# A graph network with two residual norms: the last stage runs block by block, with the two vector weight matrices multiplied once

## The edit

`groups_up_to(b)` bounds how many groups can belong to blocks 0 to b (84 for block 0, 85 for 1 and 2, then one more for each up to 92 for block 9), and `turn_agg(b)` waits for that many adds. The transposes and the copy of block 0 move into the last step of the edge loop. ScalarE's last `take_sums` moves behind the softplus of block 1. The product of the vector part of W1 with that of W2 is made once, ahead of the edge loop, so that `mixed` writes the finished vector part, for block b, straight into bank 4 + b % 2, next to the place of the scalar part; it waits until VectorE has added block b-2 from that bank. The square root and reciprocal of all blocks become, for each block, a logarithm and an exponential on ScalarE (`scale_of`); each block is normalised and stored as soon as it has them.

```diff
+        def groups_up_to(b):
+            return min(G, (E + (b + 1) * (GSZ - 1)) // GSZ)
 # ScalarE, end of the step of the edge loop
+                if left == 0:
+                    copy_agg(0)
+            def copy_agg(b):
+                act.wait_ge(s["agg_turned"], b + 1)
+                if b == 0:
+                    act.wait_ge(s["w_ready"], T)
+                if b >= 2:
+                    act.wait_ge(s["s_ready"], b - 1)
+                for u in range(2):
+                    act.activation(agg_t[:, b % 2, 4 * u:4 * u + 4, :],
+                                   ps[:, u, :].rearrange("p (m n) -> p m n", m=4), ACT.Copy).then_inc(s["agg_copied"], 1)
 # ScalarE, last stage
             take_sums(SG - 1, 0)
-            take_sums(SG - 1, 1)
-            copy_agg(0)
+            def scale_of(b):
+                act.wait_ge(s["z_step"], 4 * b + 4)
+                act.activation(rstd[:, 1, b:b + 1], mv[:, b, 1:2], ACT.Ln, bias=eps).then_inc(s["scale_ready"], 1)
+                act.wait_ge(s["scale_ready"], 2 * b + 1)
+                act.activation(rstd[:, 2, b:b + 1], rstd[:, 1, b:b + 1], ACT.Exp, scale=-0.5).then_inc(s["scale_ready"], 1)
             for b in range(NB):
                 if b + 1 < NB:
                     copy_agg(b + 1)
                 act.wait_ge(s["s_ready"], b + 1)
...
-                act.activation(sv[:, b % 2, 1:4, :], pb[:, 1:4, :], ACT.Copy).then_inc(s["v_copied"], 1)
...
-            act.wait_ge(s["var_ready"], 2)
-            act.activation(rstd[:, 1, :], rstd[:, 0, :], ACT.Sqrt).then_inc(s["std_ready"], 1)
+                if b == 1:
+                    take_sums(SG - 1, 1)
+                if b >= 2:
+                    scale_of(b - 2)
+            for b in range(NB - 2, NB):
+                scale_of(b)
 # VectorE, ahead of the edge loop
+            dve.wait_ge(s["w1_turned"], 1)
+            v.tensor_copy(W1_turned[:, :, :], ps[:, 4, 0:2 * P].rearrange("p (j f) -> p j f", j=2)
+                          ).then_inc(s["w12_step"], 1)
...
+            dve.wait_ge(s["w12_ready"], 1)
+            v.tensor_copy(W1[:, 1, :, :], ps[:, 5, 0:2 * P].rearrange("p (j f) -> p j f", j=2)
+                          ).then_inc(s["w12_step"], 1)
 # VectorE, last stage
-            for b in range(NB + 1):
+            def normalize(b):
+                dve.wait_ge(s["scale_ready"], 2 * b + 2)
+                v.tensor_scalar(X[:, b, :], X[:, b, :], mv[:, b, 0:1], rstd[:, 2, b:b + 1], ALU.subtract, ALU.mult
+                                ).then_inc(s["out_ready"], 1)
+            for b in range(NB + 2):
                 if b < NB:
                     softplus(b)
-                if b >= 1:
+                if 1 <= b <= NB:
                     residual(b - 1)
-            ...
+                if b >= 2:
+                    normalize(b - 2)
 # TensorE
+            def turn_agg(b):
+                pe.wait_ge(s["agg_added"], 16 * groups_up_to(b))
+                if b == 0:
+                    pe.wait_ge(s["hid_full"], SG)
+                else:
+                    pe.wait_ge(s["agg_copied"], 2 * b)
...
+            def mixed(b):
+                pe.wait_ge(s["agg_copied"], 2 * b + 2)
+                if b == 0:
+                    pe.wait_ge(s["sums_taken"], G - 1)
+                else:
+                    atleast(pe, s["sv_ready"], b - 1)
+                    atleast(pe, s["z_step"], 4 * (b - 2) + 2 if b >= 2 else 0)
+                a = agg_t[:, b % 2, :, :]
+                mm(ps[:, 2 + b % 2, 0:P], W1[:, 0, 0, :], a[:, 0, :], start=True, stop=False)
+                mm(ps[:, 2 + b % 2, 0:P], W1[:, 0, 1, :], a[:, 1, :], start=False, stop=True).then_inc(s["s_ready"], 1)
+                for i in range(3):
+                    for j in range(2):
+                        mm(ps[:, 4 + b % 2, P + i * P:2 * P + i * P], a[:, 2 + 3 * j + i, :], W1[:, 1, j, :],
+                           start=(j == 0), stop=(j == 1))
+            def project(b):
+                pe.wait_ge(s["sv_ready"], b + 1)
+                mm(ps[:, 4 + b % 2, 0:P], sv[:, b % 2, :], W2[:, 0, :], start=True, stop=True).then_inc(s["o_ready"], 1)
 # in the last step of the edge loop, before its fourth tile
+                    if k == 3 and left == 0:
+                        turn_agg(0)
 # after the edge loop
-            pe.wait_ge(s["agg_added"], 16 * G)
-            turn_agg(0)
-            for b in range(NB + 1):
+            mixed(0)
+            turn_agg(1)
+            for b in range(1, NB + 1):
+                if b < NB:
+                    mixed(b)
                 if b + 1 < NB:
                     turn_agg(b + 1)
-                if b < NB:
-                    mix(b)
-                if b >= 1:
-                    project(b - 1)
+                project(b - 1)
```

More of the change, by code:

```diff
@@ L137, in gnn_resnorm @@
         rstd = sb("rstd", [P, 3, NB])
+        eps = rstd[:, 0, 0:1]
         gather_idx = sb("gather_idx", [P, 2, KT], I32)
@@ L271, in gnn_resnorm @@
         assert 4 * T * REC + 8 * NA <= 8 * NB * D
+        W1_turned = at(R_G + 4 * T * REC + 8 * NA, "W1_turned", [P, 2, P])
+        assert 4 * T * REC + 8 * NA + 8 * P <= 8 * NB * D
         half_agg = NB * NA // 2
@@ L278, in gnn_resnorm @@
         agg_t = at(R_HT, "agg_t", [P, 2, 8, P])
-        sv = at(R_HT + 8192, "sv", [P, 2, 4, P])
+        sv = at(R_HT + 8192, "sv", [P, 2, P])
         s_tmp = at(R_HT + 12288, "s_tmp", [P, 2, 3, P])
@@ L286, in gnn_resnorm @@
             "edge_weights_loaded", "raw_loaded", "raw_own_loaded", "bias_loaded", "w_hi", "w_split", "pads_written",
-            "consts_made", "zeroed", "rounded", "sort_step", "src_raised", "dst_raised", "counts_ready", "blocks_known", "totals_ready",
+            "consts_made", "zeroed", "eps_made", "rounded", "sort_step", "src_raised", "dst_raised", "counts_ready", "blocks_known", "totals_ready",
             "rec_padded", "edge_copied", "norm_sq",
@@ L296, in gnn_resnorm @@
             "va_ready", "edges_summed", "agg_added", "sums_taken", "agg_zeroed", "filter_prep", "idx_copied",
-            "agg_turned", "agg_copied", "s_ready", "s_step", "v_copied", "sv_ready", "o_ready",
-            "z_step", "out_ready", "written")}
+            "agg_turned", "agg_copied", "s_ready", "s_step", "sv_ready", "o_ready",
+            "w1_turned", "w12_step", "w12_ready", "z_step", "scale_ready", "out_ready", "written")}
         gathered = [[sem(f"gathered_{h}_{k}") for k in range(KT)] for h in range(2)]
@@ L791, in _ @@
             take_sums(SG - 1, 0)
-            take_sums(SG - 1, 1)
[L795 to L801, removed]
-            copy_agg(0)
+            act.wait_ge(s["eps_made"], 1)
+            def scale_of(b):
[3 more added lines that the diff above has]
+                act.activation(rstd[:, 2, b:b + 1], rstd[:, 1, b:b + 1], ACT.Exp, scale=-0.5).then_inc(s["scale_ready"], 1)
             for b in range(NB):
@@ L808, in _ @@
                 if b >= 2:
-                    act.wait_ge(s["o_ready"], b - 1)
                     act.wait_ge(s["sv_ready"], b - 1)
-                pb = ps[:, 2 + b % 2, :].rearrange("p (m n) -> p m n", m=4)
-                act.activation(s_tmp[:, b % 2, 0, :], pb[:, 0, :], ACT.Abs).then_inc(s["s_step"], 1)
-                act.activation(sv[:, b % 2, 1:4, :], pb[:, 1:4, :], ACT.Copy).then_inc(s["v_copied"], 1)
+                act.activation(s_tmp[:, b % 2, 0, :], ps[:, 2 + b % 2, 0:P], ACT.Abs).then_inc(s["s_step"], 1)
                 act.wait_ge(s["s_step"], 3 * b + 1)
@@ L1045, in _ @@
             step(v.reciprocal(rstd[:, 2, :], rstd[:, 1, :]))
+            v.memset(eps, LN_EPS).then_inc(s["eps_made"], 1)
             for b in range(NB):
@@ L1142, in softplus @@
                 dve.wait_ge(s["s_step"], 3 * b + 3)
-                dve.wait_ge(s["v_copied"], b + 1)
                 if b >= 2:
                     dve.wait_ge(s["o_ready"], b - 1)
-                v.scalar_tensor_tensor(out=sv[:, b % 2, 0, :], in0=ps[:, 2 + b % 2, 0:P], scalar=0.0,
+                v.scalar_tensor_tensor(out=sv[:, b % 2, :], in0=ps[:, 2 + b % 2, 0:P], scalar=0.0,
                                        in1=s_tmp[:, b % 2, 2, :], op0=ALU.max, op1=ALU.add).then_inc(s["sv_ready"], 1)
@@ L1151, in residual @@
                 po = ps[:, 4 + b % 2, :]
-                n = b * 4
+                n = 4 * b
                 v.tensor_tensor(X[:, b, 0:P], X[:, b, 0:P], po[:, 0:P], ALU.add).then_inc(s["z_step"], 1)
@@ L1399, in sums @@
                    ).then_inc(s["edges_summed"], 1)
+            ag = agg[:, :].rearrange("p (b m f) -> p b m f", b=NB, m=8)
+            def turn_agg(b):
[4 more added lines that the diff above has]
+                    pe.wait_ge(s["agg_copied"], 2 * b)
+                for m in range(8):
+                    last = nc.tensor.transpose(ps[:, m // 4, (m % 4) * P:(m % 4 + 1) * P], ag[:, b, m, :], ident[:, :])
+                last.then_inc(s["agg_turned"], 1)
+            def mixed(b):
[15 more added lines that the diff above has]
```

(17 more changed lines are left out.)

## The program it belongs to

```python
agg = jax.ops.segment_sum(x_ij, idx_i, num_segments=n)         # 8 sums of 128 channels for each node
S = agg[:, :2 * F] @ (W1_s / np.sqrt(2 * F))
V = jnp.einsum('nmi,mc->nci', agg[:, 2 * F:8 * F].reshape(n, 2 * F, 3), W1_v) / np.sqrt(2 * F)
S = shifted_softplus(S)
S = S @ (W2_s / np.sqrt(C))
V = jnp.einsum('nci,cd->ndi', V, W2_v) / np.sqrt(C)
return jnp.concatenate([S, V.reshape(n, 3 * C)], axis=1)
...
x = _layernorm(x + _L0_gnn_ref(...), axis=-1)
x = _layernorm(x + _L1_gnn_ref(...), axis=-1)      # _layernorm(x): (x - mean) / sqrt(var + 1e-5)
```

## The kernel as it stood

| what | us |
|---|---|
| median of 3 runs (lowest, highest) | 1267.11 (1266.54, 1268.2) |
| the profiled execution | 1266.41 |
| its span in the profile | 1264.7 |
| TensorE, VectorE, ScalarE, GpSimd busy | 1130.8, 895.0, 751.6, 600.6 |
| ScalarE's last two copies of sums (L749) begin at | 1195.74 and 1200.93 |
| the last accumulating DMA ends, and the first transposes of the last stage begin | 1211.1 and 1211.17 |
| the last matmuls of W1 (`mix` of the tenth block) end | 1249.5 |
| the ten normalisations (L1171), from and to | 1255.31 to 1259.96 |
| end of the span, after the last store | 1264.7 |

### One profiled run, no edit

How to read it: one execution, slowest core, us unless ns; L and a number is a source line. 1 busy time by engine, 2 the same in 40 slices (tenths; PEclk the granted TensorE clock), 3 DMA queues, 4 the chain that set the end, 5 groups by cost and what they waited for, 6 DMA issues and landing times.

```text
span 1264.7 us, 21985 instructions
## 1 busy us (share of the span) xinstructions
PE 1130.8 (89%) x4534; PEld 717.3 (57%) x4535; DVE 895.0 (71%) x2266; ACT 751.6 (59%) x1730; POOL 600.6 (47%) x605
## 2 busy tenths in 40 slices
PE   1888788888889999999977999999999999999865
PEld 0555544444458778778864555555555555555454
DVE  9999976666534422233368899998999899998615
ACT  3455555566551211130047988898888888898634
POOL 2677778783000000000016777776777777777400
PEclk9998999999999999999988999999999999999978
DMA  6221111110001110011054777777877878777712
GB/s 250 63 65 16 12 13 11 11 12 5 0 1 35 42 34 2 1 42 28 23 208 117 187 185 180 184 183 184 185 187 176 190 187 182 185 181 188 144 34 82
DMA packets 49789, 126.92 MB, mean 100 GB/s; under 512 B 10125, under 2 KB 16597, under 8 KB 49485
## 3 DMA queue, kind: packets, MB, share of 16 engines
q0 software_dynamic: 33408, 99.40, 34.9%
q1 hardware_dynamic: 16330, 26.85, 6.3%
HBM read 66.88 MB, written 10.92 MB: 62 GB/s over the span
## 4 chain that ended last, share of the span: by engine, by line
PE 44%; DMA 15%; DVE 15%; issue 12%; POOL 7%; ACT 3%; DVEq 1%; POOLq 1%; ACTq 0%
DMA agg<-sums_sb 15%; PE ps L1309 11%; PE ps L1198 9%; PE ps L1267 7%; DVE spread L924 5%; POOL hid L518 3%; DVE oh_dst L985 3%; PE ps L1397 3%; PE ps L1398 3%; PE ps L1384 2%; POOL rows L473 2%; DVE oh_own L983 2%; PE ps L1217 2%; POOL rec_f L510 2%; PE ps L1273 2%
## 5 line engine op out<-in xcount | busy, mean ns | idle before, releaser
L473 POOL DMA_INDIRECT rows<-node_rows,gather_idx x184 | 195.2, 1061 | 74.9 <-POOL gather_idx L468 36.7
L1384 PE MATMUL ps<-WF,hid 128*128 128x512 f32 x552 | 193.9, 460 | 0.0
L1398 PE MATMUL ps<-msg,hot 128*128 128x512 f32 x368 | 187.8, 592 | 0.0
L1397 PE MATMUL ps<-msg,hot 128*128 128x512 f32 x368 | 187.6, 591 | 0.0
L742 ACT ACTIVATE msg<-msg,rec 128x128 f32<-128x128 f32 x552 | 179.2, 388 | 3.6 <-DVE msg L1109 3.4
L644 ACT ACTIVATE AT_r<-ps 128x512 f32 (+1 forms) x276 | 125.3, 527 | 87.7 <-PE ps L1273 87.7
L522 POOL MEMSET agg<- 128x5120 f32 x1 | 4.4, 4366 | 342.0 <-PE ps L1198 342.0
L1267 PE MATMUL ps<-oh_dst,oh_own 128*128 128x512 bf16 x552 | 116.4, 347 | 35.7 <-DVE oh_dst L985 24.3
L1309 PE MATMUL ps<-GN,AT_r 128*128 128x512 f32 x600 | 143.2, 393 | 3.4 <-DVE GN L907 3.4
L486 POOL DMA_DIRECT2D agg<-sums_sb x92 | 91.6, 996 | 88.7 <-DMA agg<-sums_sb 78.3
L459 POOL DMA_INDIRECT edge_slots<-erec_b,row_i x96 | 118.3, 1232 | 29.2 <-issue 29.2
(11 more groups left out here) (215 smaller groups left out, 2104.8 us busy)
## 6 DMA issues: line engine op xcount, KB each, us to landing
agg<-sums_sb POOLq DMA_DIRECT2D x92, 512.0 KB, 4.7
x_in<-in_x SPq DMA_DIRECT2D x18, 256.0 KB, 3.5
raw<-in_L_gnn_Ws_neigh SPq DMA_DIRECT2D x3, 1024.0 KB, 6.9
edge_slots<-pads SPq DMA_DIRECT2D x8, 368.0 KB, 10.0
rec<-edge_slots SPq DMA_DIRECT2D x1, 2944.0 KB, 9.6
rows<-node_rows,gather_idx POOLq DMA_INDIRECT x184, 3.7
node_rows<-TAB SPq DMA_DIRECT2D x10, 256.0 KB, 2.6
out<-X SPq DMA_DIRECT2D x9, 256.0 KB
```

The source lines that it names most:

```text
L473: pool.indirect_dma_start(out=rows[:, h, k, :], out_offset=None, in_=table[:, :], in_offset=bass.IndirectOffsetOnAxis(ap=gather_idx[:, h, ...
L1384: last = mm(ps[:, 2 + k % 2, :], hid[:, h, h_part, k * P:(k + 1) * P], WF[:, w_part, :, :], start=False, stop=(j == 2))
L1397: mm(ps[:, bank, :], own, msg[:, k, M_SA:M_SA + 4, :], start=first, stop=last_k)
L1398: mm(ps[:, bank + 1, :], own, msg[:, k, M_SA + 4:M_ALL, :], start=first, stop=last_k).then_inc(s["edges_summed"], 1)
```

## Forecast, written ahead of the run

A ring through three engines, about 6.0 us a lap, was to bound the last stage: seven laps from 1205 to 1247, then 10.5 and 3, 1263.5 on the metric with 0.5 for the product; up to 10 for the clock gave 1272 (1261 to 1282).

## On the chip

The kernel now needs 1.1% more time.

| what | before | after |
|---|---|---|
| median, us (runs, lowest to highest), timed side by side | 1267.65 (4, 1266.54 to 1269.35) | 1281.12 (4, 1277.03 to 1285.62) |
| ratio, 95% interval | | 1.0106 (1.0067 to 1.0145) |
| span of the profiled execution | 1264.7 | 1281.0 |
| last edge matmul ends | 1197.6 | 1204.6 |
| from there (before: from the first transposes, 1211.1) to the end | 53.6 | 76.4 |

The kernel became slower by 1.1%. The last stage does begin 6.5 us sooner on its own axis (1204.6 against 1211.1), but it takes 22.8 us more, and 22.8 - 6.5 is the 16.3 us between the spans. The edge matmuls themselves end 7.0 us later; 0.9 of it is the eight transposes of block 0 that now stand among them.

What follows compares the result with a forecast made beforehand.

Steps and rivals of the forecast that it cites:

- The ring: Last stage: copy, softplus and additions, `mixed`, transposes and hand-overs wait in a circle, about 6.0 us a lap against 3.5.
- the weights' product: Ahead of the edge loop: multiplying the vector parts of W1 and W2 once was to add 0.5 us.
- The clock: TensorE in the last stage: halved speed in about four laps of eight, 2.6 us each, 10 us less some escaped.
- The stage was to begin at 1197.6: Last stage: starts when the edge matmuls end, about 1197.6, with block 1's transposes ending near 1201.
- The adds are no limit: Last stage: with block 1's transposes ending near 1201, the adds would no longer hold the stage back; no size given.
- the end is short: After block 9's transposes: `mixed(9)`, softplus, two residuals and last norms add 10.5 us, the store 3.
- The sum: Whole kernel: span to 1261, 1263.5 on the metric, then 10 us less some for slow laps, giving 1272 us.
- The strongest way to the other side: Last stage: TensorE stays at 2.4 GHz through the laps, 1263.5 us, slightly faster; chance 0.30 for faster by over 0.2%.

## Review

### Why the prediction was right, and where it was off

The main cause of the loss is a ring through three engines. `mixed` of a block waits for the bank that VectorE empties two blocks back; VectorE empties it only after the softplus of the block between; ScalarE makes that softplus only after copying this block; and TensorE issues this block's transposes behind the previous `mixed`. At full clock a lap of the ring takes 6.20 us where TensorE's plain run of work took 3.5 us a block. With the transposes issued ahead of `mixed`, and nothing else altered, a lap took 3.31 us and the kernel 1244.6 us, not 1281.1: the one order is worth about 35 us (36.5 between the medians, 34.8 by the ratios to the kernel before).

- **The ring was foretold at about 6.0 us a lap.** It was 6.20 to 6.25 where the clock did not fall. Right. At full clock throughout, with TensorE's rest filled, the ring and the cost of the weights' product together made the kernel 0.21% (0.11 to 0.31) slower than before; the rest of the 1.1% is the clock.
- **The clock was to fall in about four of eight laps and cost up to 10 us.** It lengthened six of the eight, by 1.3 to 2.6 us each. With TensorE's rest filled by matmuls whose results are not used, the same eight laps took 49.6 us and not 61.0, and the kernel 1269.4 us and not 1281.1. So 11.3 us of laps were the clock's. The mechanism held; that the sum did too is partly luck, as more laps were hit (six, not four) and each lost less (1.9 us in the mean, not 2.6). The Trainium skill, on the page "TensorE: Matmul & The Clock Gate", section "HAM oscillation — how this bites in real kernels", describes a matmul kernel whose short bursts are parted by waits, so that the clock falls in the waits and the bursts begin at the lower one. The trace agrees in part: TensorE waited 3.0 us in each lap and six of eight laps had work at 1.2 GHz, but of seven falls two (at about 1231.7 and 1262.4) came when the next burst had already begun, and in the rest from 1243.6 the clock did not fall.
- **The stage was to begin at 1197.6, with 0.5 us for the weights' product.** This is the step that failed, a term sized too small. The last edge matmul ended at 1204.6, and block 1's transposes at 1207.3 instead of near 1201. The product of the weights, put into the kernel before by itself, made it slower by 0.35% (0.23 to 0.48), about 4.4 us. I had counted the work of the product and not what stands in line behind it: VectorE's 4.33 us zeroing had filled its wait for the matmuls that make the first edges' weights, and now began only after the copy of the turned weights, so that the first message came 3.2 us later. A further 1.6 us of the profiled execution arose ahead of anything that the change touches, and 1.2 us inside the edge loop, without a cause that a run shows.
- **The adds are no limit, and the end is short.** The last accumulating DMA was issued at 1215.1 and the transposes that need it began at 1264.6. From the end of block 9's transposes to the end of the span I had 13.5 us; it was 13.4 with the clock kept up (1254.4 to 1267.8) and 14.8 in the kernel after, whose last `mixed` ran at the lower clock. Right.
- **The sum.** Block 1's transposes end 6.3 us late; from there to the end of block 9's it took 58.9 us against 46 and up to 10 for the clock; the end is 1.3 us longer. That is the way from a forecast span of about 1271 to the 1281.0 of the profiled execution. All three misses go one way, and the forecast of 1272 us was 9 us too low: the measured 1281.12 us lies inside the range of 1261 to 1282 by 0.9 us only, and two of the four executions (1282.93 and 1285.62) lie beyond it, so that the range held is in part luck.
- **The strongest way to the other side,** a clock that stays up through the ring with 1263.5 us, did not happen. Even where the clock was kept up the kernel took 1269.4 us: the product cost about 3.9 us more than that sum has for it, and eight laps of 6.20 us 1.6 more than at 6.0.

The idea of the change was sound. With the transposes issued ahead of `mixed`, the span ends 23.0 us before that of the kernel before (1241.7 against 1264.7): 9.5 from the earlier start (1201.6 against 1211.1) and 13.5 from a shorter stage (40.1 us against 53.6). Some 3.9 of these 13.5 us are the clock. In the kernel before TensorE had rested 13.5 us ahead of the stage, and its first pieces ran at 1.2 GHz: two blocks' transposes took 1.98 and 1.97 us, where the later ones take 0.87, and one `mix` 3.42 us (1216.29 to 1219.70), where the later ones take 1.74.

```profile
1211.17 1.98 PE ps L1439 x8
...
1217.14 1.28 PE ps L1451 x2
```

With the transposes left behind `mixed` and the outputs spread over four PSUM banks instead of two, the kernel took 1256.1 us.

### What to carry to other kernels

When a change makes a stage cheaper by letting one engine write straight into what another empties, walk once round from that wait to itself, in each engine's program order, and add the durations: the lap is the rate, whatever the busy shares say. Here the ring opened by moving one piece of work, the next block's transposes, ahead of the one that waits, with no further memory (1244.6 us); more banks opened it too, but less far (1256.1 us). For work put ahead of a loop, look for what stands in line behind it on each engine, and not for its own microseconds.

### What the runs showed of the hardware

- Between 1214 and 1270 of the kernel after, where TensorE rested 2.9 to 3.1 us in each lap and never longer, the granted clock fell to 1.2 GHz seven times. In the rest from 1219.4 it fell 2.0 us after the last matmul (the window from 1221 has 0.73); in the rest from 1243.6, 3.1 us long, it did not fall. In the kernel before it had fallen 5.0 us after one rest began.
- The clock's return can be wasted: it rose at about 1228.3, when the slow work had just ended, and fell at 1231.7 with the next work 0.4 us old.
- The kernel after scatters over 8.6 us in four runs, the same kernel with the rest filled over 3.9 us in ten and with the transposes first over 2.0 us in four. The four times of the kernel after rise as their mean granted clocks fall: 1277.03, 1279.32, 1282.93 and 1285.62 us at 0.974, 0.971, 0.970 and 0.967. An estimate from these: 0.007 of 1281 us is 9 us of clock, about the 8.6 us of scatter. So in these four runs the scatter goes with the clock; at which instants it fell is read for one execution alone, and why they differ stays open.
